# The router as the stationary operand, in four groups of 32 output partitions, with the logits turned back

### Which function is being tuned?

```python
h = relu(adj2 @ (layernorm(x) @ W1))        # adj2 = adj * adj
h = relu(adj2 @ (h @ W2))
x = x + adj2 @ (h @ W3)
tokens = layernorm(x).reshape(-1, 128)
logits = tokens @ router_w.T                 # 8 experts
rw, re = top_k(softmax(logits), 2);  rw = rw / rw.sum(-1)
out = tokens
for e in range(8):
    h = gelu(tokens @ w1[e] + b1[e], approximate=False)
    out = out + combine[:, e:e+1] * (h @ w2[e] + b2[e])
x = x + out
```

### What does the change do?

The router's tile is padded with zeros to 32 columns and becomes the stationary operand; the tokens of the four batches stream through it, and each batch's product goes to 32 of the 128 partitions of `turn_ps`. ScalarE copies this to `logits_t`, and one transpose on TensorE, `turn_lanes`, turns it back, so that a batch's eight logits stand at columns 32 b to 32 b + 7 of `route_ps`. The wait for `ends_moved` goes with the transpose. In the stage loop the copy is ScalarE's first work of pass s, and the transpose stands behind the first hidden chunk of that pass.

```diff
-        router = sb("router", [P, E])
+        router = sb("router", [P, LANE])          # LANE = 32
+        logits_t = sb("logits_t", [P, P])
-        RANK_AT = 64
-        logits = route_ps[:, 0:B * E].rearrange("p (b e) -> p b e", b=B)
+        RANK_AT = B * LANE
+        logits = route_ps[:, 0:B * LANE].rearrange("p (b e) -> p b e", b=B)[:, :, 0:E]
...
-            sp.dma_start(router[:], router_t).then_inc(router_loaded, DONE)
+            sp.wait_ge(consts_zero, 1)
+            sp.dma_start(router[:, 0:E], router_t).then_inc(router_loaded, DONE)
...
+            nc.gpsimd.memset(router[:, E:], 0.0)
...
             def turned(group):
                 act.wait_ge(xt_product, group + 1)
                 if group >= 1:
+                    act.wait_ge(lanes_product, group)
+                nc.scalar.activation(xt[:], turn_ps[:], ACT.Copy).then_inc(xt_ready, 1)
+
+            def lanes_out(group):
+                act.wait_ge(lanes_product, group + 1)
+                if group >= 1:
                     act.wait_ge(logits_product, group)
-                nc.scalar.activation(xt[:], turn_ps[:], ACT.Copy).then_inc(xt_ready, 1)
+                nc.scalar.activation(logits_t[:], turn_ps[:, 0:P], ACT.Copy).then_inc(lanes_ready, 1)
...
             for s in range(GROUPS):
+                if s >= 2:
+                    lanes_out(s - 2)
                 hidden2(s, 0)
...
             turned(GROUPS - 2)
+            lanes_out(GROUPS - 2)
             s3_high(GROUPS - 1)
...
                 if j == 5:
                     turned(GROUPS - 1)
+                if j == 6:
+                    lanes_out(GROUPS - 1)
...
             def turn(group):
                 pe.wait_ge(xhat2_done, group + 1)
+                if group >= 1:
+                    pe.wait_ge(lanes_ready, group)
...
             def route(group):
                 pe.wait_ge(xt_ready, group + 1)
+                for b in range(B):
+                    last = nc.tensor.matmul(turn_ps[b * LANE:(b + 1) * LANE, 0:P], router[:],
+                                            xt[:, b * P:(b + 1) * P], start=True, stop=True)
+                last.then_inc(lanes_product, 1)
+
+            def turn_lanes(group):
+                pe.wait_ge(lanes_ready, group + 1)
                 if group >= 1:
                     pe.wait_ge(ends_moved, group)
-                for b in range(B):
-                    last = nc.tensor.matmul(route_ps[:, b * E:(b + 1) * E], xt[:, b * P:(b + 1) * P], router[:],
-                                            start=True, stop=True)
-                last.then_inc(logits_product, 1)
+                nc.tensor.transpose(route_ps[:, 0:P], logits_t[:], ident[:]).then_inc(logits_product, 1)
...
                 graph_hidden2(s, 0)
                 if s == GROUPS - 1:
                     turn_list(0)
+                if s >= 2:
+                    turn_lanes(s - 2)
                 graph_hidden2(s, 1)
...
                     run_blocks(-2, 0)
+                    turn_lanes(s - 1)
                 graph_as3(s)
...
             route(GROUPS - 1)
-            run_blocks(5, BLOCKS)
+            run_blocks(5, 7)
+            turn_lanes(GROUPS - 1)
+            run_blocks(7, BLOCKS)
```

More of the change, by code:

```diff
@@ L58, in gnn_moe_kernel @@
     NOWHERE = PAIRS * SLOTS - 1
+    LANE = 32
     RECIPROCAL_BITS = 20
@@ L290, in gnn_moe_kernel @@
         xt_ready = sem("xt_ready")
+        lanes_product = sem("lanes_product")
+        lanes_ready = sem("lanes_ready")
         logits_product = sem("logits_product")
```

### What does the profiler show before the change?

The page is one execution under the profiler, slowest core; times in us unless marked ns, Lnnn a source line. Parts: engine busy times, 40 slices in busy tenths (PEclk is TensorE's granted clock), DMA queues, the critical chain, the costliest instruction groups (busy, mean ns, idle before and its releaser), DMA issues.

```text
span 416.0 us, 9343 instructions
## 1 busy us (share of the span) xinstructions
PE 380.1 (91%) x2771; PEld 346.3 (83%) x2771; DVE 243.9 (59%) x1114; ACT 213.4 (51%) x511; POOL 235.9 (57%) x332
## 2 busy tenths in 40 slices
PE   5599999999999999999999999979789799999970
PEld 5488989989989989989989988868678599999970
DVE  2615277577577577567577557699445455566550
ACT  2245545545545545545544544455356466676650
POOL 5171246465565465465465453566767457677671
PEclk9999999999999999999999999999999999999996
DMA  6029002022022022022021011686898789888810
GB/s 211 2 72 341 27 26 78 14 65 78 20 59 78 14 65 77 14 65 78 14 64 53 13 41 51 186 250 193 262 306 235 209 251 266 239 225 240 225 27 0
DMA packets 42799, 49.24 MB, mean 118 GB/s; under 512 B 6865, under 2 KB 37266, under 8 KB 42747
## 3 DMA queue, kind: packets, MB, share of 16 engines
q1 hardware_dynamic: 35070, 34.84, 30.6%
q0 software_dynamic: 5664, 11.94, 8.0%
q10 hardware_dynamic: 2016, 1.86, 1.3%
HBM read 32.53 MB, written 17.85 MB: 121 GB/s over the span
## 4 chain that ended last, share of the span: by engine, by line
PE 79%; DVE 5%; SPq 5%; issue 3%; ACTq 2%; DMA 2%; POOL 1%; ACT 1%; POOLq 0%; DVEq 0%
PE chain_ps L1061 13%; PE pair_ps L1013 8%; PE pair_ps L1014 7%; PE pair_ps L1015 7%; PE pair_ps L1041 7%; PE pair_ps L1124 6%; PE h_ps L1111 6%; PE ax_ps L1022 3%; PE route_ps L1082 3%; PE h_ps L1031 3%; PE h_ps L1033 2%; PE h_ps L1032 2%; PE ax_ps L1102 2%; PE pair_ps L1120 2%; PE turn_ps L1074 1%
## 5 line engine op out<-in xcount | busy, mean ns | idle before, releaser
L545 POOL DMA_INDIRECT out_dram<-block_out,block_rows x87 | 85.3, 981 | 37.4 <-DVE block_out L826 19.3
L536 POOL DMA_INDIRECT sorted_rows<-rows,dest x60 | 58.8, 980 | 67.3 <-DVE dest L739 53.6
L934 ACT ACTIVATE h_t<-pair_ps 128x512 f32<-128x512 f32 x64 | 38.3, 598 | 86.8 <-PE pair_ps L1015 84.8
L1061 PE MATMUL chain_ps<-w_sb,h_t 128*128 128x128 f32 x512 | 67.5, 275 | 0.0
L1061 PEld LDWEIGHTS chain_ps<-w_sb,h_t 128*128 128x128 f32 x512 | 64.8, 191 | 2.8
L958 ACT ACTIVATE block_hid<-h_ps,block_up 128x128 f32<-128x128 f32 x174 | 54.4, 365 | 12.8 <-PE h_ps L1111 12.0
L1013 PE MATMUL pair_ps<-ah_hi,w_hi 128*128 128x512 f32 x128 | 55.4, 433 | 4.0 <-DVE a_lo L594 3.3
L821 DVE SCALAR_TENSOR_TENSOR block_sum<-pair_ps,block_rows 128x128 f32<-128x128 f32 x87 | 30.4, 350 | 45.2 <-PE pair_ps L1124 42.6
L1124 PE MATMUL pair_ps<-down_sb,block_hid 128*128 x348 | 54.5, 279 | 0.4 <-ACT block_hid L958 0.4
L1111 PE MATMUL h_ps<-block_xt,block_up 128*128 128x128 f32 x348 | 53.9, 278 | 0.0
L1014 PE MATMUL pair_ps<-ah_lo,w_hi 128*128 128x512 f32 x128 | 50.9, 397 | 0.0
(11 more groups left out here) (161 smaller groups left out, 735.6 us busy)
## 6 DMA issues: line engine op xcount, KB each, us to landing
block_rows<-sorted_rows SPq DMA_DIRECT2D x87, 130.0 KB, 3.0
block_up<-in_pair_up SPq DMA_DIRECT2D x87, 129.0 KB
x_sb<-in_x SPq DMA_DIRECT2D x16, 256.0 KB, 3.1
down_sb<-in_pair_down SPq DMA_DIRECT2D x1, 3584.0 KB, 15.1
sorted_rows<-empty_rows SPq DMA_DIRECT2D x15, 130.0 KB, 4.6
sorted_rows<-empty_rows ACTq DMA_DIRECT2D x14, 130.0 KB
out_dram<-block_out,block_rows POOLq DMA_INDIRECT x87, 3.3
sorted_rows<-rows,dest POOLq DMA_INDIRECT x60, 2.7
```

Of the source, the lines that this page charges most:

```text
L536: nc.gpsimd.indirect_dma_start(out=sorted_rows, out_offset=bass.IndirectOffsetOnAxis(ap=dest[group % 2][:, b:b + 1], axis=0), in_=rows[r][ ...
L545: nc.gpsimd.indirect_dma_start(out=out, out_offset=bass.IndirectOffsetOnAxis(ap=block_rows[r][:, ID_AT:ID_AT + 1].bitcast(u32), axis=0), i ...
L934: nc.scalar.activation(h2_t[:, j, :], pair_ps[j % 2][:], ACT.Relu).then_inc(h2_ready, 1)
L1061: last = nc.tensor.matmul(chain_ps[:, b * F:(b + 1) * F], h2_t[:, j, b * P:(b + 1) * P], w3_sb[:, j, :], start=(j == 0 and b == 0), stop=( ...
```

### How long did it take before?

| | before |
|---|---|
| median of 3 runs | 418.77 us (418.62 to 419.15) |
| profiled execution, its own time | 417.74 us |
| its span | 416.0 us |
| PE busy | 380.1 us (91%) |
| PEld (weight loads) busy | 346.3 us (83%) |
| VectorE (DVE) busy | 243.9 us (59%) |
| ScalarE (ACT) busy | 213.4 us (51%) |
| GpSimd (POOL) busy | 235.9 us (57%) |
| TensorE in the chain that ended last | 79% |

### Did it help?

New time over old: 1.0057, so slower.

The changed kernel is slower by about half a per cent: 421.17 us median of 7 runs (420.71 to 423.52) against 419.26 us of the kernel before, run beside it (7 runs, 418.62 to 420.44). The ratio is 1.0057, with a 95% interval of 1.0033 to 1.0081, or 1.4 to 3.4 us. The forecast was 417.1.

The account below looks back on a forecast made before the run. The prediction took TensorE, back to back in the graph stages, as the bound. From 418.8 us it summed -1.8 for the groups, -0.5 and +0.5 around the last group and blocks, +0.1 at the start: about 417.1, range 413.8 to 421.9.

Parts of the forecast that it names:

- That TensorE is what ends last throughout the graph stages, with slack on ScalarE and VectorE: Graph stages, about 15.3 us a group: TensorE's work is back to back and ends last; ScalarE and VectorE have slack.
- That the set of four products costs 0.55 us: Router in each group: products into different groups of 32 output partitions overlap, so 0.55 us replaces 0.87; an estimate.
- That the transpose costs 0.2 us: Added between two f32r products: 0.11 us for itself plus the seam, next pitch 0.33 in place of 0.23; together 0.2.
- The sum of a pass: Each group changes by 0.55 + 0.2 - 0.87 = -0.12 us, over 15 groups -1.8.
- That ScalarE's copy fits and the logits come in time: Each group: the copy fits before the first hidden chunk ends; logits land about 163.8, VectorE reads at 163.86, no stall.
- The last group: The router's 0.96 us wait for the ends moves behind other blocks; about 0.5 us comes back, as the token copy takes over.
- ScalarE's order ahead of the blocks, 0.5 us lost: Ahead of the blocks the last graph copy on ScalarE now stands behind the logits copy: 0.5 us lost.
- The padded router and its wait at the start, 0.1 us: Start of the kernel: the padded router and its wait cost about 0.1 us.
- The strongest way to slower: The four groups don't overlap, the set stays at 0.88 us, and 15 times 0.2 us make 421.8; chance 0.35.

### Why was the prediction wrong?

The main cause of the slower time: the change shortens TensorE's work at a place where the pass was held by another chain, ScalarE's and VectorE's split of the aggregated activations into a high and a low part, and adds a transpose where TensorE is what holds it. In each pass TensorE now stands idle for 0.36 us behind the router's products, and the transpose costs 0.12. A pass of the stage loop went from 15.68 to 15.79 us; with 14 such passes that is 1.6 us of the 1.4 to 3.4 measured.

**That TensorE is what ends last throughout the graph stages, with slack on ScalarE and VectorE.** This is the step that failed. The prediction read TensorE's back-to-back rows as the bound, and counted the router's 0.87 us as time on the path, which a shorter set would give back. But the first hidden product behind them needs the low part of the aggregated activations as well, and that comes over ScalarE's copy and VectorE's subtraction, 3.37 us after the aggregation's products began. It came 3.37 us after them before the change, after it, with the transpose put ahead of it, and with no router product there at all. Moving the old router product away from its place, into the part that TensorE alone holds, made the pass 0.92 us longer and opened a wait of 0.71. It had been filler: work that fills a wait and costs nothing there. The rows that told it were in the trace before: VectorE's `ah_lo` ran until 161.99, and the product that waits for it started at 162.05. No idle time was shown only because the router's work happened to be as long as the wait.

Part of this wait is the program's own. It stands ahead of all six products of the first hidden chunk, for both halves of `ah_lo`, while the first three of them read only the first halves; in the changed kernel the first half of `ah_lo` was done at 162.92 us (162.23 + 0.69), 0.95 before the first of these products. Whether a wait for each half makes the pass shorter wasn't tried.

**That the set of four products costs 0.55 us.** Right, and that the groups overlap was the reasoning; that the size fits to the hundredth is luck, as it was a guess between 0.22 and 0.88. Put where nothing hides it, such a set made the pass 0.55 us longer; with all four on the same 32 output partitions it was 1.20. The Trainium skill, page "TensorEngine Tiling (Array Packing)", section "Key Properties", says that tiles can load and multiply in parallel and that a change of tiling mode drains the engine. The trace agrees with both: 0.36 us against 0.99 for the eight instructions, and 0.37 us in which no weights were loaded ahead of the set.

**That the transpose costs 0.2 us.** Right in kind, too large in size. As an extra transpose in the kernel before it made the pass 0.10 us longer, and in the changed kernel the two steps around it are 0.12 longer. The prediction added the transpose's own 0.11 to a seam of 0.10, the longer pitch of the product behind f32 work. But the next f32r product started 0.02 us behind the transpose (165.37 and 165.39): little more than the seam is paid.

**The sum of a pass.** Forecast 0.55 + 0.2 - 0.87 = -0.12, over 15 groups -1.8 us; measured +0.11, over 14 passes +1.6. The saving of 0.32 became idle time, and the transpose remained. The length of a pass, given as about 15.3 us, was 15.68; the sum doesn't use it.

**That ScalarE's copy fits and the logits come in time.** Right: the copy ran from 163.57 to 163.85, and ScalarE's next work, on the first hidden chunk, began at 165.57; VectorE first reads the logits 5.19 us after the aggregation's products began (165.69 - 160.50), where it was 5.18 before (163.86 - 158.68).

**The last group.** The router's wait of 0.96 us for VectorE's last counts shrank to one of 0.65 for the token copy, and the set was shorter, so the next block's transpose came 2.77 us behind the group's token transposes (282.07 - 279.30) and not 3.61 (280.17 - 276.56). It came to nothing: a few blocks later TensorE waited 0.80 us for VectorE's `block_out`. From the last group's token transpose to the first dense product it is 12.9 us in both kernels (276.56 to 289.48, 279.30 to 292.24). That VectorE's work between the blocks sets this stretch is read from the rows; no run isolates it.

**ScalarE's order ahead of the blocks, 0.5 us lost.** TensorE's wait for the copy of a block's transposed rows did grow there, from 0.46 to 0.89 us, but it only swallowed what the shorter router set had given back just ahead of it (the next block's transpose came 0.35 us behind the set's start and not 0.89). From the last group's first products to its token transpose it is 0.2 us more in all: 0.12 for each of the two logits transposes in this stretch, less 0.05 that the shorter set kept against the longer wait.

**The padded router and its wait at the start, 0.1 us.** TensorE's first instruction started 0.06 us later (5.00 against 4.94 us). In the profiled executions the second group started 1.04 us later, 29.39 against 28.35; but with an extra set of products in the kernel before, whose start is that of before, it was 29.36. So this difference is not the mark of the change.

**The strongest way to slower** was named as groups that don't overlap, with 421.8 us. The time came close to that number by coincidence: the groups do overlap, and the passes grew by 0.11 us and not by 0.2.

What stays open: the passes give 1.6 us and the start 0.1; the medians differ by 1.9 and the ratio says 2.4, which its interval allows to be the same. In the profiled executions the part from the last group's first products to the end was 2.2 us longer (420.7 - 250.41 against 416.0 - 247.87). The granted clock of two stretches of 20 us there was 0.91, partly the lower of its two levels (1.2 GHz), where it was 1.00 before, the upper (2.4 GHz) throughout; TensorE had been busy for 16.63 us of the 20 ahead of them, and for 16.71 of the like 20 before the change. But this part varied in the other kernels too: 168.1 us in the kernel before, 168.8 with product and transpose moved around the wait (one stretch at 0.91), and with pieces added to or moved in the kernel before 169.4, 169.6, 170.4 and, with the extra transpose, 173.3, of which the added piece in the last pass is 0.1 to 1.2. The 170.3 of the changed kernel lies among them. Whether some of it belongs to the change isn't shown.

The clock of these stretches, after (us; busy time and instructions of PE, PEld, DVE, ACT, POOL; PEclk; DMA share; GB/s):

```profile
300.00:320.00 20.00, 16.60 (x120) 15.21 (x121) 8.79 (x26) 10.85 (x37) 14.14 (x15) 0.91 0.92 270
320.00:340.00 20.00, 16.32 (x116) 14.50 (x115) 8.67 (x26) 9.47 (x31) 10.09 (x11) 0.91 0.81 221
```

### What carries over to other kernels?

Before work is taken off a busy engine, look at what the next instruction on it waits for, and when that was done. Where the operand lands just ahead of the start, as here by 0.06 us, the work may be filler, and shortening it gives idle time. What can be done with such a hole is to put into it what costs elsewhere: the same product and transpose, moved around the wait, brought the pass back from 15.79 to 15.71 us, though not below the 15.68 of the kernel before. TensorE shown busy for 20.00 of 20 us didn't rule out that another chain had the same length.

### What did the runs show of the hardware that was not expected?

- Four f32 products of 32 stationary and 128 streamed columns took 0.36 us to the next product on four groups of output partitions, and 0.99 us on one group, 2.75 times as long. Ahead of the set no weights were loaded for 0.37 us, and the pitches of the products before and behind it rose from 0.23 to 0.32 and 0.34, so the set costs 0.55 us where it stands exposed.
- A single 128x128 f32 transpose between f32r products of 512 columns costs 0.10 to 0.12 us; the following product starts 0.02 us behind it, and the one after that 0.32.
- From the last group's first products to the end it was 168.1 us in the kernel before and 173.3 with one transpose added to each pass, with the same block instructions; 17 runs of the kernel before took 417.66 to 421.31 us. Both spreads are larger than the effect that was looked for. The length of a pass was steady to 0.03 us within each execution, which is why the passes decide here.
